# Softmax over eight edge tiles with a deferred second half, and aggregates six pairs behind the scores

### What is the reference?

```python
for l in range(N_LAYERS):
    m = _message_passing(hidden, src, tgt, edge_types, Wq[l], bq[l], Wk[l], bk[l], Wv[l], bv[l], Eemb[l], Wo[l], bo[l], n_nodes)
    hidden = jax.nn.relu(_layer_norm(hidden + m, ln_g[l], ln_b[l]))

def _message_passing(h, src, tgt, et, Wq, bq, Wk, bk, Wv, bv, Ee, Wo, bo, n_nodes):
    Q = (h @ Wq.T + bq).reshape(-1, H, DH)      # H = 4, DH = 64
    K = (h @ Wk.T + bk).reshape(-1, H, DH)
    V = (h @ Wv.T + bv).reshape(-1, H, DH)
    scores = jnp.einsum('ehd,egd->ehg', Q[src], K[tgt]) / jnp.sqrt(jnp.float32(DH))
    attn = jax.nn.softmax(scores, axis=-1)
    msg = jnp.einsum('ehg,egd->ehd', attn, V[tgt]).reshape(-1, HID)
    msg = msg + Ee[et]
    proj = msg @ Wo.T + bo
    return jax.ops.segment_sum(proj, src, num_segments=n_nodes)
```

### What was edited?

The softmax works on four pairs (eight tiles, `GP = 4`) instead of two, in buffers of one copy instead of two. Its first half (`largest`, `shifted`) comes at the end of a group of four scores; its second half (`weights`: sum, reciprocal, product) comes after the first `best` of the next group. One `spread` follows each `best`, for the pair four behind. The exponential on ScalarE moves one step of the loop later with respect to the last scores of its group, after the queries of the second pair of the next group. The aggregates follow six pairs behind the scores instead of four, in TensorE's order and in VectorE's. TensorE's and GpSimd's code changes only through `LAG`.

```diff
--- before.py
+++ after.py
@@ -50,7 +50,11 @@
 HT = TILES // 2
 LASTP = 2 * LASTB
 HALVES = 2 * NTURN - 1
-LAG = 4
+LAG = 6
+GP = 4
+GT = PAIRS // GP
+GL = -(-LASTP // GP)
+EG = (NTURN - 1) * GT + GL
 TG = 8
 KC = D // P
 BIG = float(2.0 ** 100)
@@ -146,13 +150,13 @@
...
-        sc = sb("sc", [P, 2, UB, H, H])
-        ex = sb("ex", [P, 2, UB, H, H])
-        at_s = sb("at_s", [P, 2, UB, H, H])
+        sc = sb("sc", [P, 2 * GP, H, H])
+        ex = sb("ex", [P, 2 * GP, H, H])
+        at_s = sb("at_s", [P, 2 * GP, H, H])
         att = sb("att", [P, 2, UB, W, H, H])
...
@@ -766,45 +770,39 @@
             def e_phase(l):
                 hold(dve, S.sums_zeroed, l + 1)
 
-                def best(p, at):
-                    dve.wait_ge(S.score_done, at[p])
+                def best(q, at):
+                    m = q % GP
+                    dve.wait_ge(S.score_done, at[q])
                     dve.tensor_reduce(
-                        sc[:, p // 2 % 2, 2 * (p % 2):2 * (p % 2) + 2], bank[p % 3][:, :].rearrange("p (t g s h) -> p t g h s", t=2, g=H, s=W),
+                        sc[:, 2 * m:2 * m + 2], bank[q % 3][:, :].rearrange("p (t g s h) -> p t g h s", t=2, g=H, s=W),
                         AX.X, ALU.max).then_inc(S.score_read, 1)
 
-                def largest(j, at):
-                    dve.wait_ge(S.score_read, at[2 * j + 5])
-                    dve.tensor_reduce(mx[:, j % 2], sc[:, j % 2].rearrange("p t g h -> p t h g"), AX.X, ALU.max).then_inc(S.chain_m, 1)
-
-                def shifted(j, at):
-                    q = j % 2
-                    dve.wait_ge(S.chain_m, at[2 * j])
-                    dve.tensor_tensor(sx[:, q], sc[:, q], mx[:, q].unsqueeze(2).to_broadcast([P, UB, H, H]),
+                def largest(g, n, at):
+                    dve.wait_ge(S.score_read, at[GP * g + n + 3])
+                    dve.tensor_reduce(mx[:, 0:2 * n], sc[:, 0:2 * n].rearrange("p t g h -> p t h g"), AX.X, ALU.max).then_inc(S.chain_m, 1)
+
+                def shifted(n, ready):
+                    dve.wait_ge(S.chain_m, ready)
+                    dve.tensor_tensor(sx[:, 0:2 * n], sc[:, 0:2 * n], mx[:, 0:2 * n].unsqueeze(2).to_broadcast([P, 2 * n, H, H]),
                                       ALU.subtract).then_inc(S.exp_in, 1)
 
-                def total(j, bt):
-                    q = j % 2
-                    dve.wait_ge(S.exp_out, bt[j])
-                    dve.reduce_sum(sm[:, q], ex[:, q].rearrange("p t g h -> p t h g"), AX.X).then_inc(S.chain_z, 1)
-
-                def inverse(j, at):
-                    q = j % 2
-                    dve.wait_ge(S.chain_z, at[2 * j])
-                    dve.reciprocal(rc[:, q], sm[:, q]).then_inc(S.chain_m, 1)
-
-                def scaled(j, at):
-                    q = j % 2
-                    dve.wait_ge(S.chain_m, at[2 * j + 1])
-                    dve.tensor_tensor(at_s[:, q], ex[:, q], rc[:, q].unsqueeze(2).to_broadcast([P, UB, H, H]),
+                def weights(n, done, ct):
+                    dve.wait_ge(S.exp_out, done)
+                    dve.reduce_sum(sm[:, 0:2 * n], ex[:, 0:2 * n].rearrange("p t g h -> p t h g"), AX.X).then_inc(S.chain_z, 1)
+                    dve.wait_ge(S.chain_z, ct[0])
+                    dve.reciprocal(rc[:, 0:2 * n], sm[:, 0:2 * n]).then_inc(S.chain_m, 1)
+                    dve.wait_ge(S.chain_m, ct[1])
+                    dve.tensor_tensor(at_s[:, 0:2 * n], ex[:, 0:2 * n], rc[:, 0:2 * n].unsqueeze(2).to_broadcast([P, 2 * n, H, H]),
                                       ALU.mult).then_inc(S.chain_z, 1)
-
-                def spread(i, j, at, u):
-                    q = j % 2
-                    dve.wait_ge(S.chain_z, at[2 * j + 1])
+                    dve.wait_ge(S.chain_z, ct[1])
+
+                def spread(i, p):
+                    m = p % GP
+                    b, u = m // 2, 2 * (m % 2)
                     dve.tensor_tensor(
-                        att[:, q, u:u + 2].rearrange("p t s g h -> p t s (g h)"),
-                        at_s[:, q, u:u + 2].rearrange("p t g h -> p t (g h)").unsqueeze(2).to_broadcast([P, 2, W, H * H]),
-                        onehot[:, ds((i * TURN + j) * UB + u, 2), :].unsqueeze(3).to_broadcast([P, 2, W, H * H]),
+                        att[:, b, u:u + 2].rearrange("p t s g h -> p t s (g h)"),
+                        at_s[:, 2 * m:2 * m + 2].rearrange("p t g h -> p t (g h)").unsqueeze(2).to_broadcast([P, 2, W, H * H]),
+                        onehot[:, ds(i * TILES + 2 * p, 2), :].unsqueeze(3).to_broadcast([P, 2, W, H * H]),
                         ALU.mult).then_inc(S.att_ready, 1)
 
                 def windows(i):
@@ -823,42 +821,52 @@
                                       a.rearrange("p (h s) -> p h s", h=H), ALU.add).then_inc(S.chain_a if u == 0 else S.chain_b, 1)
 
                 def turn(i, first, last):
-                    at = [dve.snap(l * EP + i * PAIRS + p + 1) for p in range(2 * PAIRS - LAG + 1)]
-                    bt = [dve.snap(l * EB + i * TURN + j + 1) for j in range(TURN)]
-
                     steps = LASTP if last else PAIRS
-
-                    def late(p, u):
-                        if p >= LAG or not first:
-                            if last and p == steps:
-                                return
-                            add((p - LAG) % PAIRS, u, at, p)
-
-                    for j in range(steps // 2):
-                        best(2 * j, at)
-                        best(2 * j + 1, at)
-                        largest(j, at)
-                        late(2 * j + 1, 0)
-                        shifted(j, at)
-                        late(2 * j + 1, 1)
-                        total(j, bt)
-                        inverse(j, at)
-                        scaled(j, at)
-                        spread(i, j, at, 0)
-                        if 2 * j + 2 == LAG:
+                    at = [dve.snap(l * EP + i * PAIRS + p + 1) for p in range(2 * PAIRS - LAG)]
+                    gt = [dve.snap(l * EG + i * GT + g + 1) for g in range(GT)]
+                    before = None if first else dve.snap(l * EG + i * GT)
+                    ct = [dve.snap((l * EG + i * GT) * 2 + k + 1) for k in range(2 * GT)]
+                    ct_before = None if first else [dve.snap((l * EG + i * GT) * 2 + k - 1) for k in range(2)]
+
+                    for q in range(steps):
+                        g, m = q // GP, q % GP
+                        n = min(GP, steps - GP * g)
+                        if m == 0 and g:
+                            dve.wait_ge(S.exp_in, gt[g - 1])
+                        elif m == 0 and not first:
+                            dve.wait_ge(S.exp_in, before)
+                        best(q, at)
+                        if m == 0 and g:
+                            weights(GP, gt[g - 1], ct[2 * g - 2:2 * g])
+                        elif m == 0 and not first:
+                            weights(GP, before, ct_before)
+                        if g or not first:
+                            spread(i, q - GP)
+                        if m == n - 1:
+                            largest(g, n, at)
+                        if q == LAG:
                             windows(i)
-                        late(2 * j + 2, 0)
-                        spread(i, j, at, 2)
-                        late(2 * j + 2, 1)
+                        if q >= LAG or not first:
+                            add((q - LAG) % PAIRS, 0, at, q)
+                        if m == n - 1:
+                            shifted(n, ct[2 * g])
+                        if q >= LAG or not first:
+                            add((q - LAG) % PAIRS, 1, at, q)
 
                 turn(0, True, False)
                 with nc.vector.Fori(1, NTURN - 1) as i:
                     turn(i, False, False)
                 turn(NTURN - 1, False, True)
+                for p in range(LASTP - GP, GP * (GL - 1)):
+                    spread(NTURN - 1, p)
+                windows(NTURN - 1)
                 at = [dve.snap(l * EP + EP + p + 1) for p in range(PAIRS)]
+                weights(LASTP - GP * (GL - 1), dve.snap(l * EG + EG), [dve.snap((l * EG + EG) * 2 + k - 1) for k in range(2)])
                 for p in range(LAG):
                     for u in range(2):
                         add(LASTP - LAG + p, u, at, p)
+                    if GP * (GL - 1) + p < LASTP:
+                        spread(NTURN - 1, GP * (GL - 1) + p)
                 dve.wait_ge(S.chain_b, at[LAG + 1])
                 dve.sem_inc(S.edges_all, 1)
 
@@ -1221,9 +1229,9 @@
                     act.activation(kt_s[:, p % 2], bank[3 + p % 2][:, :].rearrange("p (u c n) -> p u c n", u=2, n=P),
                                    ACT.Copy).then_inc(S.kT_ready, 1)
 
-                def exps(i, j):
-                    act.wait_ge(S.exp_in, act.snap(l * EB + i * TURN + j + 1))
-                    act.activation(ex[:, j % 2], sx[:, j % 2], ACT.Exp).then_inc(S.exp_out, 1)
+                def exps(n, ready):
```

(22 more changed lines are left out.)

### What did one profiled run look like?

How to read it: one execution, slowest core, us unless ns; L and a number is a source line. 1 busy time by engine, 2 the same in 40 slices (tenths; PEclk the granted TensorE clock), 3 DMA queues, 4 the chain that set the end, 5 groups by cost and what they waited for, 6 DMA issues and landing times.

```text
span 4104.3 us, 103781 instructions
## 1 busy us (share of the span) xinstructions
PE 3487.7 (85%) x32589; PEld 2727.7 (66%) x32590; DVE 2766.5 (67%) x7723; ACT 2186.7 (53%) x6734; POOL 2400.8 (58%) x2505
## 2 busy tenths in 40 slices
PE   5888868888888898888888898888888888699990
PEld 2444647777777657777777756777777766489990
DVE  6777458888888747888888855888888863400002
ACT  3888755555555455555555545555555532144440
POOL 3777147777777427777777615777777732121114
PEclk9888989999999899999999989999999987699995
DMA  2000245555551035555553024555555023255544
GB/s 70 0 1 0 90 130 152 164 145 150 147 146 24 12 124 164 154 164 147 145 153 82 1 78 144 152 166 154 150 143 146 1 66 94 75 192 189 179 146 130
DMA packets 235884, 469.03 MB, mean 114 GB/s; under 512 B 86687, under 2 KB 137004, under 8 KB 227454
## 3 DMA queue, kind: packets, MB, share of 16 engines
q0 software_dynamic: 153920, 321.66, 28.2%
q1 hardware_dynamic: 81870, 146.23, 10.7%
HBM read 572.57 MB, written 50.37 MB: 152 GB/s over the span
## 4 chain that ended last, share of the span: by engine, by line
DVE 31%; PE 24%; issue 17%; DVEq 7%; ACT 4%; POOL 2%; DMA 1%; ACTq 0%; POOLq 0%; SPq 0%
DVE sc L771 12%; DVE arena L821 6%; PE bank L1644 5%; PE bank L1656 5%; DVEq L811 3%; DVE sm L788 2%; ACT ex L1226 2%; DVE rc L793 2%; DVE sx L782 2%; PE bank L1488 2%; PE bank L1415 2%; DVE at_s L798 2%; DVE att L804 2%; PE bank L1444 2%; DVEq L819 2%
## 5 line engine op out<-in xcount | busy, mean ns | idle before, releaser
L556 POOL DMA_INDIRECT arena<-kv_d,gidx x1764 | 1828.1, 1036 | 563.1 <-issue 423.4
L1444 PE MATMUL bank<-qbd,kt_s 128*128 128x128 f32 x7056 | 997.0, 285 | 275.2 <-ACT kt_s L1221 269.4
L1444 PEld LDWEIGHTS bank<-qbd,kt_s 128*128 128x128 f32 x7056 | 912.1, 195 | 421.4 <-ACT kt_s L1221 408.8
L804 DVE TENSOR_TENSOR att<-at_s,arena 128x512 f32<-128x512 f32 x882 | 610.7, 693 | 91.2 <-DVE at_s L798 75.9
L1454 PE MATMUL bank<-att,arena 128*64 128x64 f32 x14112 | 617.7, 231 | 19.2 <-DVE att L804 9.5
L1226 ACT ACTIVATE ex<-sx 128x64 f32<-128x64 f32 x441 | 113.0, 256 | 953.7 <-DVE sx L782 902.4
L1454 PEld LDWEIGHTS bank<-att,arena 128*64 128x64 f32 x14112 | 496.6, 140 | 173.4 <-issue 148.4
L771 DVE TENSOR_REDUCE sc<-bank 128x32 f32<-128x512 f32 x882 | 568.8, 686 | 59.0 <-PE bank L1444 45.3
L1431 PE MATMUL bank<-ident,arena 128*128 128x128 f32 x3528 | 551.8, 279 | 33.2 <-DMA arena<-kv_d,gidx 31.8
L1221 ACT ACTIVATE kt_s<-bank 128x512 f32<-128x512 f32 x882 | 519.0, 588 | 32.8 <-PE bank L1431 27.6
L821 DVE TENSOR_TENSOR arena<-bank,arena 64x64 f32 x1764 | 393.0, 223 | 164.6 <-PE bank L1454 98.3
(11 more groups left out here) (234 smaller groups left out, 4086.9 us busy)
## 6 DMA issues: line engine op xcount, KB each, us to landing
arena<-in_pack SPq DMA_DIRECT2D x56, 1030.0 KB, 5.1
arena<-kv_d,gidx POOLq DMA_INDIRECT x1764
kv_d<-arena SPq DMA_DIRECT2D x50, 256.0 KB, 2.0
xin<-hid_d SPq DMA_DIRECT2D x75, 128.0 KB, 2.0
arena<-in_w SPq DMA_DIRECT2D x8, 1024.0 KB, 5.8
y_d<-arena SPq DMA_DIRECT2D x56, 128.0 KB, 3.4
kv_d<-arena SPq DMA_DIRECT2D x5, 1280.0 KB, 5.2
hid_d<-arena SPq DMA_DIRECT2D x50, 128.0 KB, 2.0
```

The source lines that it names most:

```text
L556: pool.indirect_dma_start(kv[:, t // UB, t % UB, :], None, kv_d, bass.IndirectOffsetOnAxis(gidx[:, h, t - h * HT:t - h * HT + 1], 0), boun ...
L804: dve.tensor_tensor(att[:, q, u:u + 2].rearrange("p t s g h -> p t s (g h)"), at_s[:, q, u:u + 2].rearrange("p t g h -> p t (g h)").unsque ...
L1444: ins = mm(bk[:, o:o + P], kt_s[:, p % 2, u, c, :], qbd[:, p % 4, u, :], start=False, stop=(c == KC - 1), skip_group_check=True)
```

### How long did it take before?

| what | value |
|---|---|
| median of three runs | 4117.73 us (4106.81 to 4122.85) |
| profiled execution, its own time | 4106.1 us |
| its span in the profile | 4104.3 us |
| busy share of the span: TensorE, VectorE, GpSimd, ScalarE | 85%, 67%, 58%, 53% |
| mean granted TensorE clock over the span, as a share of full | 0.925 |
| chain that ended last, largest lines | L771 12%, L821 6% (VectorE) |

### What was predicted before the run?

GpSimd's gathers were to bound the changed loop at 2.61 us a pair instead of 2.80: at most 165 us won, less some 10 for drain and 25 for jitter, giving 130 us and 3988 us, range 3945 to 4075.

### Faster or slower?

The kernel now needs 0.85% less time.

The changed kernel took 4077.7 us (median of 10 runs, 4062.26 to 4086.89) against 4111.8 us before (median of 10, 4105.43 to 4122.85): a ratio of 0.9915, with a 95% interval of 0.9899 to 0.993. That is 34 us faster, where 130 were forecast, and it lies just above the range of 3945 to 4075.

A forecast was written before the change was run, and what follows sets the result against it.

The forecast's parts named there:

- VectorE's loop set the pace: Loop before the change: VectorE needs up to 5.0 of 5.6 us for two pairs, its small operations waiting besides.
- the exponential ahead of the copy of keys: ScalarE's order: the exponential precedes the next copy of keys, for which the scores' weight loads waited 70.2 us.
- the gathers would bind next: GpSimd after the change: gathers at 1.305 us each, 2.61 us a pair, so at most 165 us won in all.
- The five small operations for eight tiles: Softmax on VectorE: five operations of about 0.33 us each per four pairs, run half as often as before.
- The way to the slower side: Later aggregates free gather slots later; TensorE and GpSimd wait 0.05 us more a pair, ending near 4160; slower: chance 0.10.
- the size of the next limit: GpSimd's stream: 355 us for 272 gathers without the wait for aggregates, 1.305 us each, 2.61 us a pair.
- The 27.4 us: GpSimd's idle time before gathers put down to aggregates, 27.4 of 92.2 us, taken as removable.
- The mean of a gather: GpSimd's gathers: 281.9 us busy for 272 gathers, carried unchanged into the estimate for the changed kernel.
- a longer drain at the end of each layer: End of each layer: two more aggregates and a softmax to drain, some 10 us off the gain.
- jitter: Jitter between engines that are now close in pace, some 25 us off the gain.
- VectorE's own need: VectorE's loop after the change: four pairs need 7.3 + 5 x 0.33 us, about 2.24 us a pair.

### Why was the prediction right in direction and too large?

**Main cause.** The change did relieve the loop of VectorE and TensorE, from 2.78 to 2.55 us a pair when half of the gathers were left out (126 and 137 pairs in 350 us; 4102.3 us for the kernel before, 3924.5 for the changed one). In the real kernel the loop then ran into the stream of gathers on GpSimd. From the first gather to the last the three layers took 2438.5 us before and 2437.6 after, although GpSimd's real waits in that stream (gaps beyond the ordinary 0.30 us) fell from 43 us to 0.2: the stream had become as slow as the old loop, because VectorE's spread, the operation that spreads a pair's weights over the 16 nodes of its window, holds up a gather that begins while it runs. With the spread replaced by an operation of the same length with one SBUF input, the changed kernel took 3961.4 us, 116 less than its 4077.7, and its gathers 1.006 instead of 1.065 us on average. The same replacement left the kernel before at 4114.4 us, against 4113.65: there the loop, not the stream, set the pace.

**What was right.** The prediction said that VectorE's loop set the pace, that the many small operations of the softmax and the exponential ahead of the copy of keys made it so, and that the gathers would bind next. The runs bear this out: the exponential's wait for VectorE went from 145.1 us in 400 to 3.0 in 350, and the wait of the scores' weight loads for the copy of keys, 70.2 us in 400 before, gave way to one for the gathers' data. How much of the relief comes from fewer operations and how much from the later exponential was not separated; putting the aggregates two pairs later, alone, gave nothing (4113.4 us against 4109.3). The five small operations for eight tiles were estimated at 1.65 us and took 0.373 + 0.294 + 0.378 + 0.353 + 0.293 = 1.69; there luck helped, since the two reduces and the reciprocal came out above the 0.33 us that each was given, and the two others below it. The way to the slower side, that TensorE and GpSimd would wait for the later spread and aggregates, did not come: in 350 us GpSimd waited 1.2 us for aggregates, and the weight loads of the aggregates 0.9 us for a spread.

**The step that failed** is the size of the next limit. The prediction took the 272 gathers of a stretch before the change, added their busy time, their idle time and the index copies, took off the 27.4 us of idle time that stood in the waits as GpSimd's wait for aggregates, and got 355 us, 1.305 us a gather, 2.61 us a pair. The stream in fact ran at 2437.6 / 1764 = 1.382 us a gather, 2.76 us a pair, 0.077 us a gather or 136 us in all above the estimate. Two things were mixed in it.

- The 27.4 us were taken off whole. But 55 gaps stood in that row, and 0.30 us of each is the ordinary gap between two gathers, which stays whoever is named as releaser: 16.5 us, so that some 11 were a wait. Over the whole run before, real waits of GpSimd came to 43 us of 2438.5, so its stream without them was (2438.5 - 43) / 1764 = 1.358 us a gather: 0.053 x 1764 = 93 us of the error.
- The mean of a gather was taken as a constant, and it is not one. It grew from 1.036 to 1.065 us when the waits went, since 511 instead of 359 gathers began during a spread: 51 us, of which shorter index copies (50.1 to 42.3 us) gave back 8. The 43 us left ate the 43 us of waits that the change removed, and the stream took as long as before. That the two are equal is chance as far as the runs show.

Chance is also that 1.305 us lies close to the 1.315 us at which the stream ran once the spread was replaced: the prediction kept the gathers that the spread lengthens, at 1.036 us on average, and took off gaps that stay.

**The other terms.** The prediction took 10 us off for a longer drain at the end of each layer (the work that is left when the last gather is done) and 25 for jitter. The drain got shorter: TensorE and VectorE, no longer slower than the gathers, had less left to do, 3 scores to read instead of 8 or 9, and took 17.5 to 18.4 us instead of 27.8 to 29.4. These 31.7 us, won once a layer and not once a pair, are nearly all of the 34 that were measured. So the right direction was in part luck: the stream, from which the gain was to come, gave 1 us, and the gain came from a term that had been counted as a loss. No loss by jitter was seen. VectorE's own need was put at 2.24 us a pair, and that was right as busy time: 282.1 us for 127 pairs, 2.22. As a floor for the loop it was too low: with half of the gathers left out the loop still took 2.55 us a pair with VectorE busy for 2.21 of them, and most of the rest were gaps in VectorE's own order. This did not decide the time here.

**The mechanism.** The Trainium skill's page "SBUF — State Buffer", section "Who interferes with whom", says that a VectorE instruction with two SBUF inputs contends with a GpSimd instruction that reads SBUF, since its second input comes through a read port that the two engines share, and that an instruction with at most one SBUF input, outside the modes in which it uses two ports, does not. The trace agrees: 511 gathers that met a spread took 1.215 us, 347 that met an `add` (aggregates added to the sums of the nodes), which has one input in PSUM, 1.001, and 339 that met a `best` (the max that reads the scores), whose input is in PSUM, 1.001. That it is GpSimd that is held, and not the queue of transfers, is borne out by its index copies, which are no transfers and took 0.47 us instead of 0.20 beside such an operation. What no run here separates is the read from the write: the replacement also wrote 32 elements a partition where the spread writes 512.

Open is also why 511 gathers met a spread after the change and 359 before, with the same 612 us of spreads. Where waits on landed gathers lead step by step to the spread, the two may fall into a fixed order in time; this was only argued, and not tried.

### What carries over to other kernels?

Before a wait is taken off as winnable, subtract the gap that the engine has anyway: compare it with the gap in stretches where nothing is waited for. When one engine is relieved, the pace of the next one has to be read from a stretch in which it runs freely, with its own operations split by what runs beside them; a mean over a stretch with slack hides what contention will cost when the slack is gone. And look at how far the leading engine is ahead at the end of a stage: that lead is won back once, however long the loop.

### What did the runs show of the hardware?

Inside the loop an indirect gather of 128 rows of 2 KB keeps GpSimd busy for 1.00 us and, where it waits for nothing, is followed by 0.30 us before the next, in all runs here. Almost only those gathers that met a VectorE operation with two SBUF inputs just after their start were longer: up to about 1.5 us beside the spread of 0.69 us, and 2.17 to 2.35 us for the three in each run that met a longer one. The same gathers with the two-input spread gone took 1.002 us (1000 to 1350 us) at the highest rate of all runs, one in 1.315 us. On VectorE a sum over twice the elements took 0.378 us instead of 0.264 and a reciprocal of twice the elements 0.353 instead of 0.253, so grouping eight tiles instead of four saved some 30% of this time and not half.
